# A chunked state-space and quantised-FFN kernel: a sixth GELU is issued ahead of the two square roots

## The chip, the cores and the metric

The kernel runs on the eight cores of one Trainium2 chip, four on each of two dies. Every core runs the same program on its own half of a sequence and exchanges nothing with the others. The metric is the device time in microseconds of the slowest core. Lines (L344) are lines of the kernel file.

## The reference

The input x is 4 x 8192 x 1024, float32. One pre-norm layer is computed: a diagonal linear recurrence with 64 states, then a feed-forward net whose weights are rounded to three values and whose activations are rounded to 8 bits per token.

```python
x = x + attn(layernorm(x))     # u = x @ W_in.T ; h = h*Abar + u*Bbar over 8192 steps ; (h*C) @ W_out.T
x = x + ffn(layernorm(x))
# ffn: h = gelu(bitlinear(x, w1)); bitlinear(h, w2);  w1: 4096 x 1024, w2: 1024 x 4096
# bitlinear: weights w / mean|w| rounded and clipped to -1..1;
#            activations x * 127 / max|x| of the token, rounded
```

## The kernel before

Each core has 4096 tokens of its own (`xo`) and, ahead of them, 4096 tokens (`xh`) whose recurrence only gives the starting state; a gate keeps or clears it. Tokens go in tiles of 128: `NCH` = 32 tiles of `xh`, then 32 of `xo`, `NIT` = 64 in all. The program is written by hand for each engine, with semaphores; there is no scheduler, and each engine does its instructions in the order in which they are written.

After a stage that reads, rounds and transposes the weights (`t1T`, `t2T` stay in SBUF), every engine runs a loop over `b`. A pass of that loop, called a block, works on several tiles at different stages:

- tile b+2: `ve_fa1a`, `ve_fa1b` (L568 to L579) take the mean and the mean square of x on VectorE, GpSimd's `gp_sq1` (L250) squaring it; `se_sqrt1` (L350) takes the root on ScalarE; `ve_fa2` (L587 to L591) normalises into `xn`.
- tile b+1: `te_fa` transposes `xn` and multiplies with `winT`; `ve_scan` (L524) is the recurrence; `se_hb` (L319) copies the state; `te_wout` (L753, L755) brings it back; `ve_fb1a` (L544, L546) adds x, which gives x2. Then `gp_sq2` (L240), `ve_fb1b` (L556 to L562), `se_sqrt2` (L344) and `ve_fb2` (L598 to L620) normalise x2 and round it into `k1s`.
- tile b of `xo`: `te_k1sT` transposes `k1s` into PSUM, `se_k1fm` (L326) copies it out.
- the tile before (`oi1` = b-NCH-1): `te_mm1` (L771) makes 8 groups g of 32 matmuls, groups in turn in the banks `pm1a` and `pm1b`; `se_gelu` (L337) takes each group into `h_sb`. `ve_back_a` takes the largest value (L634, after all 8 GELUs), which goes through TensorE and ScalarE (`te_btr` L810, L813, L816; `se_rowbc` L364, L367) to become a scale for each token, and rounds into `k2` (L657, L658, four times).
- the tile before that (`oi2` = b-NCH-2): `te_mm2` (L828), 32 tiles of two matmuls of 512 columns: tiles 0 to 23 ahead of `te_btr`, tiles 24 to 31 behind it; `ve_out` (L534) and a DMA write the result.

Group g of `te_mm1` may start once GELU g-2 has emptied its bank:

```python
if G >= 2:
    t.wait_ge(S["gelu"], G - 1)
```

ScalarE's order in a block is: `se_xnfm`, `se_hb`, GELUs 0 to 4, `se_sqrt2`, `se_sqrt1`, GELUs 5 to 7, `se_k1fm`, `se_rowbc`. GELU and square root use different activation tables, so a table load (1.28 us) precedes the first root and another precedes the next GELU. VectorE's order from the residual add on is: L544, L546, L549, `ve_fb1b`, `ve_fa1a`, `ve_fa1b`, `ve_fb2` (which waits for `se_sqrt2` at L598), `ve_fa2`, `ve_back_a`.

Of the kernel before, what the change touches and what calls it, by code (L numbers as in the profile page):

```python
# [45 lines left out]
def build_nc():  # L46
# [103 lines left out]
    with ExitStack() as ctx:  # L150
# [31 lines left out]
        def w_dma(eng, r, t):  # L182
            j = t - NWT
            _, si = P2_SLOT[j]
            i2 = si - len(P1_RING[r])
            if i2 < 2:
                eng.wait_ge(S["wa"], NP1)
            else:
                tp = P2_RING[r][i2 - 2]
                eng.wait_ge(S["q1"], tp + 1)  # L190
            eng.wait_ge(S[WSEM[r]], 16 * si)
            eng.dma_start(out=WSTG[r][i2 % 2],
                          in_=wtile(j)).then_inc(S[WSEM[r]], 16)
# [76 lines left out]
        def _(s):  # L270
# [46 lines left out]
            def se_hb(it):  # L317
                s.wait_ge(S["scan"], it + 1)
                s.copy(hb_s[:], h_s[it % 2][:])  # L319
                s.drain().then_inc(S["hb"], 1)  # L320

            def se_k1fm(oi):
                s.wait_ge(S["k1T"], oi + 1)
                if oi >= 1:
                    s.wait_ge(S["mm1"], 8 * oi)
                s.copy(k1fm[oi % 2][:], pT[:])  # L326
                s.drain().then_inc(S["k1fm_"], 1)
                s.drain().then_inc(S["pTe"], 1)

            def se_gelu(oi, g):  # L330
                s.wait_ge(S["mm1"], 8 * oi + g + 1)
                if g == 0 and oi >= 1:
                    s.wait_ge(S["k2_"], oi)
                if oi == 0 and g == 2:
                    s.wait_ge(S["q1"], NWT)
                bank = pm1a if g % 2 == 0 else pm1b
                s.activation(h_sb[:, g * 512:(g + 1) * 512], bank[:], AF.Gelu,  # L337
                             bias=0.0, scale=1.0)
                s.drain().then_inc(S["gelu"], 1)  # L339

            def se_sqrt2(it):
                oi = it - NCH
                s.wait_ge(S["sqr2q"], oi + 1)
                s.activation(TL["sqr2"][:], TL["vc2"][:], AF.Sqrt, bias=0.0,  # L344
                             scale=1.0)
                s.drain().then_inc(S["sqr2a"], 1)

            def se_sqrt1(it):
                s.wait_ge(S["sqr1q"], it + 1)
                s.activation(TL["sqr"][:], TL["vc"][:], AF.Sqrt, bias=0.0,  # L350
                             scale=1.0)
                s.drain().then_inc(S["sqr1a"], 1)

            def se_xnfm(it):
                s.wait_ge(S["xnT"], it + 1)
                if it >= 1:
                    s.wait_ge(S["umm"], it)
                s.copy(xnfm[it % 2][:], pT[:])  # L358
                s.drain().then_inc(S["xnfm_"], 1)  # L359
                s.drain().then_inc(S["pTe"], 1)  # L360

            def se_rowbc(oi):
                s.wait_ge(S["rowT"], oi + 1)
                s.copy(rowf[:], pmisc[0:1, 256:384])  # L364
                s.drain().then_inc(S["rowe"], 1)
                s.wait_ge(S["bcmm"], oi + 1)
                s.copy(sc2bc[:], pmisc[:, 384:512])  # L367
                s.drain().then_inc(S["bce"], 1)  # L368
# [4 lines left out]
            for b in range(NIT + 2):  # L373
                oi1 = b - NCH - 1
                has1 = 0 <= oi1 < NCH
                if b + 1 < NIT:
                    se_xnfm(b + 1)
                if NCH <= b + 1 < NIT:
                    se_hb(b + 1)
                if has1:  # L380
                    for g in range(0, 5):
                        se_gelu(oi1, g)
                if NCH <= b + 1 < NIT:
                    se_sqrt2(b + 1)
                if b + 2 < NIT:
                    se_sqrt1(b + 2)
                if has1:
                    for g in range(5, 8):
                        se_gelu(oi1, g)
                if 0 <= b - NCH < NCH:  # L390
                    se_k1fm(b - NCH)
                if has1:
                    se_rowbc(oi1)
# [496 lines left out]
```

## Time and profile before

| what | value |
|---|---|
| runs, slowest core | 2154.38 and 2181.16 us, median 2167.77 |
| profiled execution, its own time | 2148.4 us |
| its span, core 5, the slowest | 2146.9 us (cores 2131.7 to 2146.9) |
| busy, share of the span | VectorE 68%, TensorE 57%, ScalarE 21%, GpSimd 10% |
| mean granted TensorE clock, share of full | 0.952 to 0.957 by core |

The profile is one execution on the slowest core. Times in it count from the first instruction. A row of a timeline reads: start, duration, engine, line, operation, out<-in, how many are merged, and in brackets the idle time of the engine just before, with what ended it. TensorE's matmuls are pipelined and their ends are modelled; PEld are its weight loads, DVEq or ACTq the sequencer of an engine, "issue" a wait for nothing that the profile shows.

### The profile page before, as it was taken

How to read it: one execution, taken by the hardware profiler on the slowest of the kernel's cores; microseconds unless marked ns; L12 is line 12 of the kernel's file. 1: busy time of each engine (PE TensorE's matmuls, PEld its weight loads, DVE VectorE, ACT ScalarE, POOL GpSimd, SP SyncE). 2: the span in 40 equal slices, each digit the busy share in tenths (PEclk: the TensorE clock that was granted, in tenths of full speed). 3: DMA queues.
4: the chain of work that ended last, by engine and by line, in shares of the span. 5: the costliest groups of instructions: out<-in, count | busy, mean ns of one | idle time of the engine just before them, and what ended most of it. 6: DMA issues, size and time to landing. Idle time of an engine off the chain costs nothing.

```text
span 2146.9 us, 33812 instructions; the slowest of 8 cores (2131.7 to 2146.9 us)
## 1 busy us (share of the span) xinstructions
PE 1233.0 (57%) x12248; PEld 864.5 (40%) x12248; DVE 1449.5 (68%) x2155; ACT 444.2 (21%) x682; POOL 218.5 (10%) x164
## 2 busy tenths in 40 slices
PE   0002222221121146788788877888887788878887
PEld 0001112111111134565556555655654565556563
DVE  2665555555556557777777877777777777787753
ACT  0002222211111022222222222322222222222210
POOL 0000000112212110010001001100100010001000
PEclk9999999999999997999999999999999999999999
DMA  4974444211111100010001000000010010001000
GB/s 123 295 261 141 129 147 131 76 50 48 59 59 39 40 21 21 11 40 31 11 30 41 11 31 17 34 30 11 32 39 11 31 38 13 30 11 41 11 21 21
DMA packets 30825, 120.15 MB, mean 56 GB/s; under 512 B 3972, under 2 KB 3972, under 8 KB 28612
## 3 DMA queue, kind: packets, MB, share of 16 engines
q1 hardware_dynamic: 15428, 56.63, 8.1%
q0 software_dynamic: 9712, 38.28, 5.0%
q10 hardware_dynamic: 5520, 23.07, 3.5%
q8 instruction: 100, 1.64, 0.3%
q14 instruction: 65, 0.53, 0.1%
HBM read 101.19 MB, written 16.78 MB: 55 GB/s over the span
## 4 chain that ended last, share of the span: by engine, by line
DVE 45%; PE 18%; DMA 16%; issue 8%; DVEq 4%; ACT 4%; POOLq 4%; ACTq 1%; SPq 0%; POOL 0%
PE pout L828 9%; DMA vs<-w 8%; DVE vs L657 7%; DVE hred L634 6%; DVE k L658 5%; DMA xbT<-xh 4%; PE pm1b L771 4%; DMA xbT<-xo 3%; DVE TLblk L574 3%; POOLq L252 3%; DVE xn L591 2%; PE pm1a L771 2%; DVE vs L568 2%; DVE x L507 2%; DVE TLblk L577 2%
## 5 line engine op out<-in xcount | busy, mean ns | idle before, releaser
L828 PE MATMUL pout<-t2T,k 128*128 128x512 bf16 x2048 | 507.1, 411 | 7.8 <-DVEq L539 7.8
L828 PEld LDWEIGHTS pout<-t2T,k 128*128 128x128 bf16 x2048 | 210.9, 105 | 280.1 <-issue 81.9
L771 PE MATMUL pm1b<-k1fm,t1T 128*128 128x128 bf16 x4096 | 266.3, 226 | 67.1 <-ACTq L339 67.1
L771 PEld LDWEIGHTS pm1b<-k1fm,t1T 128*128 128x128 bf16 x4096 | 249.5, 102 | 71.4 <-issue 71.4
L771 PE MATMUL pm1a<-k1fm,t1T 128*128 128x128 bf16 x4096 | 254.1, 221 | 3.1 <-ACTq L339 3.1
L634 DVE TENSOR_REDUCE hred<-h_sb 128x128 f32<-128x4096 f32 x32 | 228.7, 7147 | 28.9 <-ACTq L339 23.1
L771 PEld LDWEIGHTS pm1a<-k1fm,t1T 128*128 128x128 bf16 x4096 | 236.9, 99 | 6.8 <-issue 3.7
L657 DVE TENSOR_TENSOR vs<-h_sb,sc2bc 128x1024 f32<-128x1024 f32 x128 | 156.9, 1226 | 79.6 <-ACTq L368 65.7
L791 PE MATMUL pT<-identb,xn 128*128 128x128 bf16 x512 | 53.5, 268 | 244.2 <-DVEq L593 244.2
L732 PE MATMUL pT<-identb,k 128*128 128x128 bf16 x512 | 64.7, 306 | 190.6 <-DVEq L511 190.6
L250 POOL TENSOR_TENSOR xn<-xbT 128x1024 f32<-128x1024 f32 x64 | 121.0, 1890 | 364.3 <-DMA xbT<-xh 219.6
L791 PEld LDWEIGHTS pT<-identb,xn 128*128 128x128 bf16 x512 | 42.7, 120 | 259.1 <-issue 252.5
L568 DVE TENSOR_SCALAR_CACHE_REDUCE vs<-xbT 128x1024 f32<-128x1024 f32 x64 | 78.1, 1220 | 89.5 <-DMA xbT<-xh 61.7
L732 PEld LDWEIGHTS pT<-identb,k 128*128 128x128 bf16 x512 | 49.5, 137 | 205.7 <-issue 205.7
L240 POOL TENSOR_TENSOR xn<-x 128x1024 f32<-128x1024 f32 x24 | 45.3, 1888 | 778.6 <-DVEq L548 778.6
L358 ACT COPY xnfm<-pT 128x1024 bf16<-128x1024 bf16 x64 | 64.8, 1012 | 266.9 <-PE pT L791 266.8
L337 ACT ACTIVATE h_sb<-pm1b 128x512 f32<-128x512 f32 x128 | 76.5, 597 | 181.6 <-PE pm1b L771 181.0
L658 DVE TENSOR_SCALAR k<-vs,TLblk 128x1024 bf16<-128x1024 f32 x128 | 104.0, 813 | 10.5 <-issue 0.4
L802 PE MATMUL pmisc<-xnfm,winT 128*64 128x128 bf16 x512 | 54.2, 270 | 97.7 <-ACTq L359 97.7
L574 DVE TENSOR_REDUCE TLblk<-xn 128x1 f32<-128x1024 f32 x64 | 78.1, 1220 | 33.7 <-POOLq L252 29.0
L337 ACT ACTIVATE h_sb<-pm1a 128x512 f32<-128x512 f32 x128 | 76.5, 597 | 109.8 <-PE pm1a L771 80.2
L802 PEld LDWEIGHTS pmisc<-xnfm,winT 128*64 128x64 bf16 x512 | 42.9, 142 | 110.3 <-issue 110.3
(153 smaller groups left out, 1225.9 us busy)
## 6 DMA issues: line engine op xcount, KB each, us to landing
xbT<-xh SPq DMA_DIRECT2D x16, 1024.0 KB, 5.0
xbT<-xo SPq DMA_DIRECT2D x16, 1024.0 KB, 5.1
out<-out_s POOLq DMA_DIRECT2D x32, 512.0 KB, 3.0
h_sb<-w SPq DMA_DIRECT2D x11, 1024.0 KB, 7.5
vs<-w ACTq DMA_DIRECT2D x11, 1024.0 KB, 7.6
vs<-w ACTq DMA_DIRECT2D x22, 512.0 KB, 3.6
h_sb<-w SPq DMA_DIRECT2D x21, 512.0 KB, 3.5
k<-w POOLq DMA_DIRECT2D x10, 1024.0 KB, 7.6
```

What stands on the lines that cost most here:

```text
L250: g.tensor_tensor(scr_sq[:], xb[it % 2][:], xb[it % 2][:], ALU.mult)
L337: s.activation(h_sb[:, g * 512:(g + 1) * 512], bank[:], AF.Gelu, bias=0.0, scale=1.0)
L568: v.tensor_scalar(vs2[:, 0:1024], xb[it % 2][:], 0.0, None, op0=ALU.add, op1=ALU.add, accum_out=TL["sm"][:, 0:1]); D_()
L574: v.tensor_reduce(TL["sq"][:, 0:1], scr_sq[:], AX.X, ALU.add)
L634: v.tensor_reduce(hred[:, 0:128], h3, AX.X, ALU.max, apply_absolute_value=True)
L657: v.tensor_tensor(vq, hs, bcb, ALU.mult); D_()
L658: v.tensor_scalar(k2[:, q * 1024:(q + 1) * 1024], vs2[:, 0:1024], TL["C_t"][:, 0:1], TL["nC_t"][:, 0:1], op0=ALU.add, op1=ALU.add); D_()
L732: ti = t.transpose(pT[:, f * 128:(f + 1) * 128], wqb[j % 2][:, f * 128:(f + 1) * 128], identb[:])
L771: ti = t.matmul(reg, t1T[:, k * 4096 + m * 128:k * 4096 + (m + 1) * 128], k1fm[oi % 2][:, k * 128:(k + 1) * 128], start=(k == 0), stop=(k ...
L791: ti = t.transpose(pT[:, f * 128:(f + 1) * 128], xn[it % 2][:, f * 128:(f + 1) * 128], identb[:])
L802: ti = t.matmul(pmisc[0:64, 0:128], winT[:, k * 64:(k + 1) * 64], xnfm[it % 2][:, k * 128:(k + 1) * 128], start=(k == 0), stop=(k == 7))
L828: ti = t.matmul(pout[:, d * 512:(d + 1) * 512], k2[:, hk * 128:(hk + 1) * 128], t2T[:, hk * 1024 + d * 512:hk * 1024 + d * 512 + 512], sta ...
```

## The change

GELU 5 moves ahead of the two square roots; GELUs 6 and 7 stay behind them. Nothing else is altered: no instruction is added or removed, and the orders of TensorE, VectorE, GpSimd and the DMA queues are as before.

```diff
                 if has1:
-                    for g in range(0, 5):
+                    for g in range(0, 6):
                         se_gelu(oi1, g)
                 if NCH <= b + 1 < NIT:
                     se_sqrt2(b + 1)
                 if b + 2 < NIT:
                     se_sqrt1(b + 2)
                 if has1:
-                    for g in range(5, 8):
-                        se_gelu(oi1, g)
+                    se_gelu(oi1, 6)
+                    se_gelu(oi1, 7)
                 if 0 <= b - NCH < NCH:
                     se_k1fm(b - NCH)
```

ScalarE in a steady block before, from its state copy (`hb_s`) to the copy of the transposed `k1s` (`k1fm`); the rows with `pm1a` or `pm1b` are GELUs 0 to 7, L344 and L350 the roots:

```order
L319 CAST hb_s<-h_s 64x128
L337 ACTIVATE h_sb<-pm1a 128x512
L337 ACTIVATE h_sb<-pm1b 128x512
L337 ACTIVATE h_sb<-pm1a 128x512
L337 ACTIVATE h_sb<-pm1b 128x512
L337 ACTIVATE h_sb<-pm1a 128x512
L344 ACTIVATE TLblk<-TLblk 128x1
L350 ACTIVATE TLblk<-TLblk 128x1
L337 ACTIVATE h_sb<-pm1b 128x512
L337 ACTIVATE h_sb<-pm1a 128x512
L337 ACTIVATE h_sb<-pm1b 128x512
L326 COPY k1fm<-pT 128x1024
```

And the same block now:

```order
L319 CAST hb_s<-h_s 64x128
L337 ACTIVATE h_sb<-pm1a 128x512
L337 ACTIVATE h_sb<-pm1b 128x512
L337 ACTIVATE h_sb<-pm1a 128x512
L337 ACTIVATE h_sb<-pm1b 128x512
L337 ACTIVATE h_sb<-pm1a 128x512
L337 ACTIVATE h_sb<-pm1b 128x512
L344 ACTIVATE TLblk<-TLblk 128x1
L350 ACTIVATE TLblk<-TLblk 128x1
L337 ACTIVATE h_sb<-pm1a 128x512
L337 ACTIVATE h_sb<-pm1b 128x512
L326 COPY k1fm<-pT 128x1024
```

The GELU of group 5 (third `pm1b` row) now stands ahead of both roots.

The last block in which a root stands among the GELUs (b = 62) has only `se_sqrt2`, since there is no further tile of x. Before:

```order
L337 ACTIVATE h_sb<-pm1a 128x512
L337 ACTIVATE h_sb<-pm1b 128x512
L337 ACTIVATE h_sb<-pm1a 128x512
L344 ACTIVATE TLblk<-TLblk 128x1
L337 ACTIVATE h_sb<-pm1b 128x512
L337 ACTIVATE h_sb<-pm1a 128x512
L337 ACTIVATE h_sb<-pm1b 128x512
```

Now:

```order
L337 ACTIVATE h_sb<-pm1b 128x512
L337 ACTIVATE h_sb<-pm1a 128x512
L337 ACTIVATE h_sb<-pm1b 128x512
L344 ACTIVATE TLblk<-TLblk 128x1
L337 ACTIVATE h_sb<-pm1a 128x512
L337 ACTIVATE h_sb<-pm1b 128x512
L326 COPY k1fm<-pT 128x1024
```

Here too one GELU, and its wait for `te_mm1`, has come between the fifth GELU and the root.

## Rows read from the trace of the kernel before

**Rows 1.** The page: span, and shares of the chain that ended last, by engine.
```profile
span 2146.9 us, 33812 instructions; the slowest of 8 cores (2131.7 to 2146.9 us)
...
DVE 45%; PE 18%; DMA 16%; issue 8%; DVEq 4%; ACT 4%; POOLq 4%; ACTq 1%; SPq 0%; POOL 0%
```

**Rows 2.** Timeline of VectorE in a block, to the next block's first L544.
```profile
1632.69 0.69 DVE L544 TENSOR_TENSOR x<-xbT,pssm 128x512 f32<-128x512 f32 x1 [0.19 <-issue]
...
1643.62 0.16 DVE L598 RECIPROCAL TLblk<-TLblk 128x1 f32<-128x1 f32 x1 [0.19 <-issue]
...
1651.32 7.16 DVE L634 TENSOR_REDUCE hred<-h_sb 128x128 f32<-128x4096 f32 x1 [0.19 <-issue]
...
1674.58 0.69 DVE L544 TENSOR_TENSOR vs<-xbT,pssm 128x512 f32<-128x512 f32 x1 [0.19 <-issue]
```

**Rows 3.** Timeline of ScalarE in that block: GELU 4, root L344, GELU 5.
```profile
1639.90 0.60 ACT L337 ACTIVATE h_sb<-pm1a 128x512 f32<-128x512 f32 x1 [1.19 <-PE pm1a L771]
1640.64 1.28 ACT L344 ACT_TABLE_LOAD   x1
1641.93 0.20 ACT L344 ACTIVATE TLblk<-TLblk 128x1 f32<-128x1 f32 x1
...
1645.19 0.60 ACT L337 ACTIVATE h_sb<-pm1b 128x512 f32<-128x512 f32 x1
```

**Rows 4.** Timeline of TensorE in that block: groups 5 and 7, `te_mm2`, `te_btr`, `te_wout`.
```profile
1639.64 1.95 PE L771 MATMUL pm1b<-k1fm,t1T 128*128 128x128 bf16 x32
...
1645.96 1.95 PE L771 MATMUL pm1b<-k1fm,t1T 128*128 128x128 bf16 x32 [2.58 <-ACTq L339]
...
1647.74 10.52 PE L828 MATMUL pout<-t2T,k 128*128 128x512 bf16 x48
...
1658.76 0.30 PE L810 MATMUL pmisc<-ident,hred 128*128 128x128 f32 x1 [0.49 <-DVEq L636]
...
1673.40 0.37 PE L753 MATMUL pssm<-woct,hb_s 64*128 64x512 bf16 x1 [1.84 <-ACTq L320]
```

**Rows 5.** Waits from 760 us on: total, times, longest; then L344's table loads.
```profile
DVE vs L657 <- ACTq L368: 65.7, 32, 2.6
...
DVE hred L634 <- ACTq L339: 23.1, 2, 12.2
...
DVE TLblk L598 <- ACTq L346: 6.9, 8, 3.9
...
L344 ACT ACT_TABLE_LOAD  x30: 1283/1283/1283, 796.1 to 2023.5; - x30
```

**Rows 6.** Timelines of VectorE and TensorE in a block that begins at 1759.86.
```profile
1778.32 7.16 DVE L634 TENSOR_REDUCE hred<-h_sb 128x128 f32<-128x4096 f32 x1 [0.19 <-issue]
...
1775.17 11.76 PE L828 MATMUL pout<-t2T,k 128*128 128x512 bf16 x48
1786.77 0.27 PE L810 MATMUL pmisc<-ident,hred 128*128 128x128 f32 x1
...
1801.60 0.58 PE L753 MATMUL pssm<-woct,hb_s 64*128 64x512 bf16 x1 [3.70 <-ACTq L320]
```

**Rows 7.** The block after it: VectorE, ScalarE, then busy times with clock (0.50).
```profile
1802.77 0.69 DVE L544 TENSOR_TENSOR x<-xbT,pssm 128x512 f32<-128x512 f32 x1 [0.19 <-PE pssm L755]
...
1813.91 0.17 DVE L598 RECIPROCAL TLblk<-TLblk 128x1 f32<-128x1 f32 x1 [0.39 <-ACTq L346]
...
1813.58 0.20 ACT L344 ACTIVATE TLblk<-TLblk 128x1 f32<-128x1 f32 x1
...
1801.60:1804.90 3.30, 3.30 (x25) 2.46 (x26) 2.97 (x5) 0.53 (x1) 0.60 (x1) 0.50 0.00 0
```

**Rows 8.** VectorE's L544 and L598 in the second and in the last of the 30 blocks.
```profile
829.41 0.69 DVE L544 TENSOR_TENSOR vs<-xbT,pssm 128x512 f32<-128x512 f32 x1 [1.81 <-PE pssm L755]
...
840.84 0.16 DVE L598 RECIPROCAL TLblk<-TLblk 128x1 f32<-128x1 f32 x1 [0.61 <-ACTq L346]
...
2015.56 0.69 DVE L544 TENSOR_TENSOR vs<-xbT,pssm 128x512 f32<-128x512 f32 x1 [0.19 <-issue]
...
2025.12 0.16 DVE L598 RECIPROCAL TLblk<-TLblk 128x1 f32<-128x1 f32 x1 [3.92 <-ACTq L346]
```

## The prediction

> **What bounds the kernel now.** I read the page first, then the chain that ended last, then one steady block engine by engine in the timelines, then the waits. A block is one pass of the loop over `b` while both tile pipelines run; there are 30 in which a `se_sqrt2` stands between the GELUs (b = 33 to 62; the 30 table loads before L344 count them, rows 5). The page's chain gives VectorE 45% of the span against TensorE's 18% and ScalarE's 4% [rows 1]. So ScalarE costs time only where VectorE or TensorE waits for it.
>
> In the block that starts at 1632.69 (VectorE's L544, the residual add) VectorE works nearly without a hole until the next L544 at 1674.58: a period of 41.89 us [rows 2]. Its chain is: tile b+1 statistics (L562 writes the variance that `se_sqrt2` needs), tile b+2 statistics (L579 does it for `se_sqrt1`), then L598, the reciprocal of the first root, 10.93 us after L544 [rows 2]. ScalarE runs GELU 4 at 1639.90, loads the square-root table at 1640.64, does the root L344 at 1641.93 and, with another load between, comes to GELU 5 at 1645.19 [rows 3]. VectorE wants that root only at 1643.62: L344 is over 1.5 us before, so part of that is slack. TensorE meanwhile has finished `te_mm1` group 5 (started 1639.64, 1.95 us) and group 6, and waits 2.58 us before group 7 at 1645.96, because group 7 needs GELU 5 done to reuse its bank. So the 24 tiles of `te_mm2` start at 1647.74, end at 1658.26, and the transpose L810 follows at 1658.76, with only 0.49 us of idle time ahead of it [rows 4]. Two engines are therefore almost tied at L810.
>
> **Part 1, the root comes one GELU later.** What is added ahead of L344 is one GELU and its wait for `te_mm1` group 5. That group ends at 1641.59 [rows 4], so GELU 5 can start near 1641.69, which is 1.79 us after GELU 4 (groups follow one another at that distance). All that stood 2.03 us behind GELU 4 (L344 at 1641.93 against 1639.90, rows 3) then stands 2.03 us behind GELU 5: L344 at 1643.72. From the start of L344 to L598, where VectorE really waits for it, is 0.33 us (1813.58 to 1813.91, rows 7). So L598 moves from 1643.62 to 1644.05, 11.36 us after L544 instead of 10.93: a loss of 0.43 us in an undisturbed block. L598 heads a chain without a gap (`ve_fb2`, `ve_fa2`, the reduce L634), so it counts whole. `se_sqrt1`, the copy L326 and the second table load also issue behind the added GELU; their input or reader is later than they are, and they cost nothing: after the change the whole ScalarE train, the last GELU included, ends over 1 us earlier than before, since GELUs 6 and 7 no longer wait for group 7. VectorE's reduce L634 needs all eight GELUs and has waited for them only 2 times [rows 5].
>
> Not every block is undisturbed. In every second one the x load sets the place of L598, at 10.7 to 12.0 us after L544, and where that is past 11.36 the loss is nil. I read L598 minus L544 in each of the 28 middle blocks, from the one that begins at 829.41 (11.43, rows 8) on, and raised it to 11.36 where it is less: 10.5 us (24 blocks pay, mostly 0.2 to 0.5; one, at 9.57, pays 1.79). The first block, where ScalarE starts behind, pays 1.3. In the last, at 2015.56, VectorE has nothing to do before the root and already waits 3.92 us for it, 9.56 us after its L544 [rows 8], so it pays the full 1.79. Sum of part 1: +13.6 us. Bounds: below, 0.43 x 15 + 1.79 = 8 us if odd blocks hide it all; above, 1.79 x 30 = 54 us if VectorE waited already everywhere. It waits in 8 blocks, 6.9 us in all [rows 5], so I stay with the block-wise sum.
>
> **Part 2, TensorE no longer waits for GELU 5.** Group 7 follows group 6 directly, so `te_mm2` starts about 2.7 us earlier. Where is that worth something? Only where L810 is held by `te_mm2` and not by L634. Rows 6 show such a block: L634 starts at 1778.32 and ends at 1785.48, but the 48 matmuls begin at 1775.17 and take 11.76 us, and L810 stands right behind them at 1786.77 (their ends are modelled); where VectorE leads, as in the block of rows 4, L810 comes 7.44 us after L634's start (1651.32, rows 2), here 8.45, so 1.0 us is lost. Of the 30 blocks 11 are such, with 0.6 to 1.0 us each, 9.9 us together. With `te_mm2` 2.7 us earlier all of them go: -9.9 us. Bounds: 0 and -9.9, and I take the whole since the lead is more than twice the largest lateness. What is late next there is L634 itself, so no more than this can be won.
>
> **Part 3, what the longer pause does to TensorE's clock.** TensorE's pause moves from before group 7 (2.58 us) to before L810, where 0.49 becomes about 0.49 + 2.7 + 0.4 = 3.6 us. The trace shows what such a pause does: after 3.70 us idle at L753 the granted clock of the next stretch is 0.50, the 1.2 GHz level, and at the same time group 1 of `te_mm1` is slow, so that the GELUs follow late: L344 comes 10.81 us after L544 instead of 9.24 [rows 6, 7]. The Trainium skill, "TensorE: Matmul & The Clock Gate", section "HAM oscillation — how this bites in real kernels", says that an engine which idles between bursts finds every next burst cold; the trace agrees as far as rows 7 go. Here that burst is the small chain L810, L813, L816 and the last 16 matmuls. The first makes VectorE's wait at L657 longer: 65.7 us in 32 times is 2.05 each, the longest 2.6 [rows 5]. Longest less mean bounds the extra at 0.55; I take 0.33, since the mean holds some slow ones already, in about 8 more blocks than now: +2.6 us (bounds 0 and 30 x 0.55 = 16). The 16 matmuls grow too, at most to twice their time at full clock, but VectorE needs them only at its fourth L657, so they stay hidden.
>
> Against this stands a gain: the long idle before L753 (3.70 against 1.84 us, rows 4 and 6) arises where those 16 matmuls ran at full clock, and that happens chiefly in blocks where L810 was late. With these gone it should be rarer. Seven of the 28 middle blocks now have a slow group 1; VectorE's slack hides nearly all of it today, but after the change there is no slack left and each costs 10.81 - 9.24 = 1.6 us. I keep 3: +4.8 us (bounds 0 and 12 x 1.6 = 19).
>
> **Sum.** 13.6 - 9.9 + 2.6 + 4.8 = +11 us. The profiled execution took 2148.4 us (span 2146.9 and 1.5 around it), so 2159.5. The runs shown are 2154.38 and 2181.16, median 2167.77, so the profiled one is the fastest of three; a typical run is some us above it, and I name 2162. Two per cent, 43 us, is about what a measurement of this kernel can tell from no change; the forecast is within it.
>
> The Trainium skill, "ScalarE: Activation LUTs", section "What ACT_TABLE_LOAD costs", puts a drain of some 1.38 us beside each 1283 ns load. By that the root would come 1.2 us later still and 30 blocks would lose another 37 us. The trace disagrees: GELU 4 ends at 1640.50, the load starts 0.14 us later and L344 directly behind it [rows 3].
>
> **Rivals.**
> *The pauses cancel fully.* No slow group 1 is left, the low clock at L810 costs nothing, and odd blocks hide half of part 1: 8 - 9.9 = about -2, some 2147 to 2152. For it: the 0.43 us is small and odd blocks have their own floor. Against: part 1 is paid by the even blocks with certainty. 16%.
>
> *Slower, by the clock.* The place is group 1 of `te_mm1`. If the pause before L753 leaves the clock low in about half of the blocks, each loses 1.6 us of VectorE time: 15 x 1.6 = 24 in place of 4.8, and with the small chain low in all blocks (10 in place of 2.6) the sum is 13.6 - 9.9 + 10 + 24 = +38, or 2186. It decides from the point where more than about 7 blocks are slow. For it: 7 of 28 are slow already, and the pause before L753 can be long because the clock came back early in the 16 matmuls. Against: a low clock at L810 makes these 16 matmuls longer, and so the pause after them shorter. 17%. With all 30 slow it is 13.6 - 9.9 + 10 + 48 = +62, 2.9%: 4%.
>
> *The lead of TensorE is worth more than I see*, over 2% faster: it needs 1.4 us a block, and no row shows more than 1.0 in 11 blocks. 1%.
>
> **How the numbers follow.** Forecast case 62%, 2152 to 2175. The range reaches to both neighbours: low 2146, high 2190. Faster by over 2%: 1%; slower by over 2%: 4%; within: 95%.
>
> **What would show it.** Right: L598 11.36 us or more after L544 in every block, waiting for L346 in more than 20 of them; no idle time of TensorE before group 7; `te_mm2` starting near 12.4 us after L544 rather than 15.0; L810 always 7.44 us behind L634's start, with about 3.6 us idle before it; the last 16 matmuls at 5 to 6.6 us. Wrong: L598 still at 10.93 (the GELU was not ready when I say), L810 still late somewhere, or L344 at 12.6 in many blocks, which is the slower rival.

## The result, and the profile after

The changed kernel takes 2173.12 us (median of 16 runs, 2165.86 to 2200.34), the kernel before 2150.43 us (median of 15 runs). The ratio is 1.0107, with a 95% interval of 1.008 to 1.0133: slower by about 23 us, less than 2%. The median of the first two runs of the kernel before, the only ones known when the prediction was made, was 2167.77 us, 17 us above that of all 15. Some executions of either kernel have a lower granted clock on all four cores of one die and are longer for it, so the ratios leave them out, the times of e1 and e5 are those of the two runs of four without it, and of the profile of e10 only cores 4 to 7 are compared.

The page of the changed kernel, its span and the shares of the chain that ended last:

```profile
span 2171.5 us, 33812 instructions; the slowest of 8 cores (2151.7 to 2171.5 us)
...
DVE 47%; PE 19%; DMA 15%; issue 8%; ACT 5%; DVEq 3%; POOLq 2%; ACTq 1%; SPq 0%; POOL 0%
```

Beside [rows 1] ScalarE has gone from 4% to 5% and VectorE from 45% to 47%. The waits from 760 us on (engine and line, what it waited for, total us, times, longest):

```profile
PE pmisc L810 <- DVEq L636: 121.4, 30, 13.9
...
DVE vs L657 <- ACTq L368: 75.6, 32, 2.7
...
DVE TLblk L598 <- ACTq L346: 29.7, 26, 5.7
...
DVE hred L634 <- ACTq L339: 21.5, 2, 10.9
```

Against [rows 5]: VectorE now waits for the first root (L598) 26 times instead of 8, and 10 us longer in all before its first L657. TensorE's wait for GELU 5 ahead of `te_mm1` group 7, 2.58 us in the block of [rows 4], is gone. Its pause is now at L810. One block in which VectorE waits for the root and not for the x load, first VectorE, then ScalarE, then TensorE:

```profile
1221.40 0.69 DVE L544 TENSOR_TENSOR x<-xbT,pssm 128x512 f32<-128x512 f32 x1 [0.19 <-issue]
...
1232.75 0.16 DVE L598 RECIPROCAL TLblk<-TLblk 128x1 f32<-128x1 f32 x1 [0.61 <-ACTq L346]
...
1240.45 7.07 DVE L634 TENSOR_REDUCE hred<-h_sb 128x128 f32<-128x4096 f32 x1 [0.19 <-issue]
...
1252.03 1.23 DVE L657 TENSOR_TENSOR vs<-h_sb,sc2bc 128x1024 f32<-128x1024 f32 x1 [2.37 <-ACTq L368]
...
1264.04 0.69 DVE L544 TENSOR_TENSOR x<-xbT,pssm 128x512 f32<-128x512 f32 x1 [0.19 <-issue]
```

```profile
1230.40 0.60 ACT L337 ACTIVATE h_sb<-pm1b 128x512 f32<-128x512 f32 x1 [1.19 <-PE pm1b L771]
1231.13 1.28 ACT L344 ACT_TABLE_LOAD   x1
1232.43 0.20 ACT L344 ACTIVATE TLblk<-TLblk 128x1 f32<-128x1 f32 x1
1232.79 0.20 ACT L350 ACTIVATE TLblk<-TLblk 128x1 f32<-128x1 f32 x1 [0.16 <-issue]
```

```profile
1231.92 1.95 PE L771 MATMUL pm1b<-k1fm,t1T 128*128 128x128 bf16 x32
1233.71 10.52 PE L828 MATMUL pout<-t2T,k 128*128 128x512 bf16 x48
1247.81 0.45 PE L810 MATMUL pmisc<-ident,hred 128*128 128x128 f32 x1 [3.58 <-DVEq L636]
1249.84 0.37 PE L813 MATMUL pmisc<-ident,TLblk 128*1 128x128 f32 x1 [1.58 <-DVEq L648]
1250.72 0.76 PE L816 MATMUL pmisc<-rowf,ones1f 1*128 1x128 f32 x2 [0.51 <-ACTq L365]
1251.41 6.28 PE L828 MATMUL pout<-t2T,k 128*128 128x512 bf16 x16
```

L598 stands 11.35 us after L544; `te_mm2` starts 12.31 us after it, 2.7 us sooner than in [rows 4]; L810 waits 3.58 us and follows L634's start by 7.36 us. But L810 itself takes 0.45 us in place of 0.30, L813 0.37 and the pair L816 0.76, and L657 comes 4.22 us behind L810. The granted clock says why (windows of the same core: length, then busy times of TensorE, its weight loads, VectorE, ScalarE and GpSimd with counts, then the clock, the DMA share and GB/s):

```profile
1247.80:1252.10 4.30, 2.20 (x6) 1.02 (x7) 1.05 (x6) 0.52 (x2) 0.00 (x0) 0.50 0.00 0
```

For the comparisons below I read, in the timelines of all eight cores, the 28 middle blocks (the second to the last but one of the 30) and took means. "Late L810" is its distance from L634's start beyond 7.44 us.

| kernel | period | L544 to L598 | late L810 | L810 to L657 | idle before L753 | blocks with L598 over 12.5, of 28 |
|---|---|---|---|---|---|---|
| before | 42.36 | 11.08 | 0.24 | 3.79 | 1.85 | 0 or 1 by core |
| changed | 43.08 | 11.70 | -0.08 | 4.21 | 1.25 | 3 to 8 |

All columns but the last are in us. Period +0.72 us = 0.62 (root) - 0.32 (L810) + 0.42 (L810 to L657). Over 28 blocks that is 20 us. On seven of the eight cores the first of the 30 has L598 1.0 us later than before (11.83 against 10.83 after L544) and the last 1.8 us (11.36 against 9.57), and with these 2.8 us the sum is the 23 us measured.

A "slow block" below is one with L598 over 12.5 us. It follows from a slow group 1 of `te_mm1`, but isn't quite the same: a group 1 of over 2.5 us (1.95 at full clock) is found in 76 of the 224 blocks of the kernel before, where VectorE's slack hides it, and in 36 of the changed kernel, 3 to 7 by core. In the changed kernel L598 stands at 13.18 us in these 36 and at 11.42 in the others.

### The profile page after: what moved, and what is told of

It reads as the page before. It is cut to its first block, busy times and chain, and to the rows that moved or that the text cites. A ratio compares the mean times of both kernels' runs of the same rounds, so it can differ in the third digit from the quotient of the medians.

```text
span 2171.5 us, 33812 instructions; the slowest of 8 cores (2151.7 to 2171.5 us)
## 1 busy us (share of the span) xinstructions
PE 1243.6 (57%) x12248; PEld 860.2 (40%) x12248; DVE 1447.1 (67%) x2155; ACT 444.0 (20%) x682; POOL 218.1 (10%) x164
## 3 DMA queue, kind: packets, MB, share of 16 engines
q8 instruction: 100, 1.64, 0.3%
## 4 chain that ended last, share of the span: by engine, by line
DVE 47%; PE 19%; DMA 15%; issue 8%; ACT 5%; DVEq 3%; POOLq 2%; ACTq 1%; SPq 0%; POOL 0%
DVE hred L634 10%; DMA vs<-w 8%; DVE vs L657 7%; PE pm1b L771 7%; PE pm1a L771 5%; DVE k L658 5%; DMA xbT<-xh 4%; DVE xn L591 2%; DVE TLblk L574 2%; POOLq L252 2%; PE pout L828 2%; DMA xbT<-xo 2%; DVE TLblk L607 2%; DVE x L507 2%; DVE x L505 1%
## 5 line engine op out<-in xcount | busy, mean ns | idle before, releaser
L828 PE MATMUL pout<-t2T,k 128*128 128x512 bf16 x2048 | 522.2, 420 | 6.1 <-DVEq L539 6.1
L771 PE MATMUL pm1b<-k1fm,t1T 128*128 128x128 bf16 x4096 | 255.0, 221 | 0.0
L634 DVE TENSOR_REDUCE hred<-h_sb 128x128 f32<-128x4096 f32 x32 | 226.4, 7075 | 27.3 <-ACTq L339 21.5
L771 PEld LDWEIGHTS pm1b<-k1fm,t1T 128*128 128x128 bf16 x4096 | 239.2, 99 | 0.0
L657 DVE TENSOR_TENSOR vs<-h_sb,sc2bc 128x1024 f32<-128x1024 f32 x128 | 156.9, 1226 | 89.5 <-ACTq L368 75.6
L658 DVE TENSOR_SCALAR k<-vs,TLblk 128x1024 bf16<-128x1024 f32 x128 | 104.0, 812 | 10.5 <-issue 0.4
L364 ACT COPY rowf<-pmisc 1x128 f32<-1x128 f32 x32 | 8.1, 254 | 421.4 <-PE pmisc L813 421.4
```

The costliest lines, as they stand in the source:

```text
L634: v.tensor_reduce(hred[:, 0:128], h3, AX.X, ALU.max, apply_absolute_value=True)
L657: v.tensor_tensor(vq, hs, bcb, ALU.mult); D_()
L658: v.tensor_scalar(k2[:, q * 1024:(q + 1) * 1024], vs2[:, 0:1024], TL["C_t"][:, 0:1], TL["nC_t"][:, 0:1], op0=ALU.add, op1=ALU.add); D_()
L771: ti = t.matmul(reg, t1T[:, k * 4096 + m * 128:k * 4096 + (m + 1) * 128], k1fm[oi % 2][:, k * 128:(k + 1) * 128], start=(k == 0), stop=(k ...
L828: ti = t.matmul(pout[:, d * 512:(d + 1) * 512], k2[:, hk * 128:(hk + 1) * 128], t2T[:, hk * 1024 + d * 512:hk * 1024 + d * 512 + 512], sta ...
```

## The experiments

The theory has two parts: the root is now the thing VectorE waits for, and TensorE's clock follows its pauses, so that moving a pause changes what runs at 1.2 GHz. The rivals are that the root still has slack, or that the slow stretches are no matter of the clock. To keep TensorE busy I filled pauses with matmuls whose result nobody reads (`te_keep`); the kernels do the full computation besides. They write to the bank `pssm`, and wait first, by `x2_`, until the residual add has read it.

**e1: fill ahead of L810 and inside `te_btr`, in the changed kernel** (pieces of the edit, not in the order of the file).

```diff
+            def te_keep(n, x2n=0):
+                if x2n > 0:
+                    t.wait_ge(S["x2_"], x2n)
+                for _ in range(n):
+                    t.matmul(pssm[:, 0:512], t2T[:, 0:128], t1T[:, 0:512],
+                             start=True, stop=True)
...
                     te_mm2(oi2, range(16, 24))
+                if has1 and has2 and b + 1 < NIT:
+                    te_keep(12, b + 2 - NCH)
...
+                if 1 <= oi < NCH - 2:
+                    te_keep(6, oi + 3)
                 t.wait_ge(S["sc2_"], oi + 1)
...
+                if 1 <= oi < NCH - 2:
+                    te_keep(1)
                 t.wait_ge(S["rowe"], oi + 1)
```

> The changed kernel, with 12 idle-filling matmuls of 512 columns (into the pssm bank, never read) ahead of L810, 6 between L810 and L813 and 1 between L813 and L816. Clock theory (the longer pause lowers TensorE's clock at L810 in every block): VectorE's wait before its first L657 falls from 2.36 us mean back to about 1.96, the last 16 matmuls of te_mm2 take 3.6 us, but then the pause before L753 grows to some 3.4 us, group 1 of te_mm1 is slow in nearly all blocks and L598 comes near 12.9 us after L544: in sum 12 us won, 40 lost, about 1.3% over the changed kernel, 2195 to 2205 us. Rival (the longer wait at L657 has another cause, such as ScalarE): it stays at 2.3 us or more while the granted clock there is full, and the time is that of the changed kernel, 2173.

Measured: 2192.14 and 2192.23 us, 19 us over the changed kernel and 3 us below the range expected. L810 to L657 is 3.71 us, the last 16 matmuls take 3.63, the idle time before L753 is 3.38, and L598 comes 12.88 us after L544, with 23 or 24 of 28 blocks over 12.5; period 43.82. A block of it, TensorE and then VectorE:

```profile
1221.55 0.58 PE L753 MATMUL pssm<-woct,hb_s 64*128 64x512 bf16 x1 [3.33 <-ACTq L320]
...
1223.32 3.62 PE L771 MATMUL pm1b<-k1fm,t1T 128*128 128x128 bf16 x32
1226.73 2.19 PE L771 MATMUL pm1a<-k1fm,t1T 128*128 128x128 bf16 x32
1228.76 1.95 PE L771 MATMUL pm1b<-k1fm,t1T 128*128 128x128 bf16 x32
...
1251.86 0.30 PE L810 MATMUL pmisc<-ident,hred 128*128 128x128 f32 x1 [1.05 <-DVEq L636]
...
1254.91 3.63 PE L832 MATMUL pout<-t2T,k 128*128 128x512 bf16 x16
```

```profile
1222.72 0.69 DVE L544 TENSOR_TENSOR x<-xbT,pssm 128x512 f32<-128x512 f32 x1 [0.19 <-PE pssm L755]
...
1236.73 0.16 DVE L598 RECIPROCAL TLblk<-TLblk 128x1 f32<-128x1 f32 x1 [3.27 <-ACTq L346]
...
1255.53 1.23 DVE L657 TENSOR_TENSOR vs<-h_sb,sc2bc 128x1024 f32<-128x1024 f32 x1 [1.96 <-ACTq L368]
```

The same block from L753 on and in the last 16 matmuls, in the columns of the window above; the clock is 0.50 in the one and 1.00 in the other:

```profile
1221.60:1225.00 3.40, 3.40 (x26) 2.57 (x27) 3.07 (x5) 0.48 (x1) 0.75 (x1) 0.50 0.00 0
1254.90:1258.50 3.60, 3.60 (x20) 1.70 (x20) 2.75 (x3) 0.27 (x1) 0.00 (x0) 1.00 0.02 5
```

Group 1 of `te_mm1` takes 3.62 us instead of 1.95 after the pause before L753, and every GELU and the root come later by that. So the low clock at `te_btr` costs 0.50 us a block (4.21 against 3.71) and at the same time shortens the pause before L753, by stretching the 16 matmuls in front of it. Curing the one without the other made the kernel slower, as expected, though by 19 us and not by the 28 of its sum: 23.4 blocks in place of 4.8 are slow, and they lose 1.18 us a block in the mean over all 28, from which 0.50 won before L657 goes off.

**e2: the same, with 10 more ahead of L753.**

```diff
                         if wout_it is not None:
+                            te_keep(10, wout_it - NCH)
                             te_wout(wout_it)
```

> As e1, and 10 more filling matmuls ahead of L753. Clock theory: full clock at L810 and in group 1 of te_mm1, L598 11.36 us after L544 in nearly all blocks, wait before L657 1.96 us; against the changed kernel -0.41 x 28 and -4 x 1.6, so 2153 to 2158 us, 1.000 to 1.004 of the kernel before. What is left over an undisturbed kernel is then the late root alone. Rival: if the slow blocks come from something other than the clock, L598 at 12.9 stays in 3 or 4 blocks, and the time stays above 2165.

Measured: 2157.52 us, ratio to the kernel before 1.0032 (1.0004 to 1.006). L598 at 11.43, L810 to L657 3.71, period 42.37, at most one slow block by core; a group 1 of over 2.5 us is left in 1 of 224 blocks, against 186 in e1. Of the 23 us of the change 16 are gone with nothing altered but filling. The rival falls.

**e3: the kernel before, filled ahead of group 7, inside `te_btr` and ahead of L753.** The edits inside `te_btr` and ahead of L753 are those of e1 and e2; the new one is

```diff
+                    if g == 7 and wout_it is not None:
+                        te_keep(8, wout_it - NCH + 1)
                     if G >= 2:
                         t.wait_ge(S["gelu"], G - 1)
```

> The kernel before, with 8 filling matmuls ahead of group 7, 6 and 1 inside te_btr and 10 ahead of L753. Clock theory: no late L810, no slow group 1, wait before L657 1.96 us, L598 10.93 us after L544; against the kernel before -6.6, -3.6 and -3.9 us, so about 0.9935 of it, 2136 to 2140 us. Rival (L810 is late because te_mm2 starts late, whatever the clock): L810 is still late in 6 to 10 blocks and the ratio is 0.997 or more.

Measured: 2140.86 us, ratio 0.9962 (0.9948 to 0.9976): faster than both kernels, by less than expected. Late L810 0.00, L598 at 10.96, L810 to L657 3.71, period 41.92, all as expected; the blocks alone would give 12 us, the time shows 8 to 10. The first of the 30 blocks begins later in this profile, at 781.9 to 792.3 us by core against 772.6 to 787.4 in the kernel before. Why is open.

e2 and e3 differ in the place of the root and GELU 5 and in where the pause ahead of L810 or group 7 is filled, with the mean granted clock at 0.99 in both. Their periods are 42.37 and 41.92: the root's delay alone is worth 0.45 us a block, where the prediction had 0.43 for a block without a wait for x and 10.5 / 28 = 0.38 in the mean. One block of each, VectorE, of e2 and then e3:

```profile
1215.87 0.69 DVE L544 TENSOR_TENSOR x<-xbT,pssm 128x512 f32<-128x512 f32 x1 [0.19 <-issue]
...
1227.23 0.16 DVE L598 RECIPROCAL TLblk<-TLblk 128x1 f32<-128x1 f32 x1 [0.62 <-ACTq L346]
```

```profile
1218.90 0.16 DVE L598 RECIPROCAL TLblk<-TLblk 128x1 f32<-128x1 f32 x1 [0.19 <-issue]
1226.59 7.14 DVE L634 TENSOR_REDUCE hred<-h_sb 128x128 f32<-128x4096 f32 x1 [0.19 <-issue]
1237.69 1.23 DVE L657 TENSOR_TENSOR vs<-h_sb,sc2bc 128x1024 f32<-128x1024 f32 x1 [1.96 <-ACTq L368]
```

In e2 L598 waits for the root at 11.36; in e3 the engine comes to it without a wait.

**e4: seven GELUs ahead of the roots.**

```diff
-                    for g in range(0, 6):
+                    for g in range(0, 7):
                         se_gelu(oi1, g)
...
-                    se_gelu(oi1, 6)
                     se_gelu(oi1, 7)
```

> The changed kernel with one more GELU (6) ahead of the roots, so seven before and one behind. Root theory: L598 comes 1.79 us later still, near 13.15 us after L544, in 30 blocks: +50 us or so over the changed kernel, 2220 to 2228 us. Rival (the loss of the change is all of the clock, the root has slack): L598 moves but the next block's L544 does not, and the time stays within 5 us of 2173.

Measured: 2218.21 us, ratio 1.0329 (1.0301 to 1.0357), 45 us over the changed kernel and 2 us below the range expected. L544 to L598 is 13.34 us (11.70 + 1.64) and the period 44.74 (43.08 + 1.66): once the root is what VectorE waits for, the further GELU counts nearly whole. The waits of VectorE for it there (L597 is L598 of the other kernels):

```profile
DVE TLblk L597 <- ACTq L346: 83.4, 30, 7.5
```

It is under 1.79 a block since in the changed kernel some blocks already stood past 11.36 for another reason: the x load, or a slow group 1, of which this kernel has 21 in 224 blocks and the changed one 36.

**e5: the kernel before with only four GELUs ahead of the roots, the opposite move.**

```diff
-                    for g in range(0, 5):
+                    for g in range(0, 4):
...
-                    for g in range(5, 8):
+                    for g in range(4, 8):
```

> The kernel before with GELU 4 moved behind the two roots (four before, four behind), the move opposite to the change. If TensorE's lead were worth only what it gave in the change (9.9 us), this would cost about as much: 2160 us. By the rows of before it costs more: group 6 then waits for GELU 4 and starts some 4.5 us late, te_mm2 starts near 17 us after L544 in place of 15.0, L810 is 1.5 us late in every block at full clock and 3 to 4 us where that pause lowers the clock; L598 wins no more than 0.2 us. So 2200 to 2260 us, every L810 late, and the wait before L657 near 1.96 us, since no pause stands ahead of L810.

Measured: 2204.76 and 2214.88 us, the second being the profiled one; ratio 1.0287 (1.0237 to 1.0338). L598 wins 0.13 us, but L810 is late by 1.88 us in the mean, in all 28 blocks, and L634 starts 0.68 us later behind L598, since it waits for the last GELU. Period 44.47. Here are TensorE's group 6, which waits for GELU 4 and then runs at a granted clock of 0.52 (1250.2 to 1253.5), and VectorE's L634:

```profile
1250.14 3.48 PE L771 MATMUL pm1a<-k1fm,t1T 128*128 128x128 bf16 x32 [2.74 <-ACTq L339]
1253.46 1.95 PE L771 MATMUL pm1b<-k1fm,t1T 128*128 128x128 bf16 x32
```

```profile
1256.24 7.16 DVE L634 TENSOR_REDUCE hred<-h_sb 128x128 f32<-128x4096 f32 x1 [0.94 <-ACTq L339]
```

L810 to L657 is 3.71, and no pause is ahead of L810. So of the splits 4, 5, 6 and 7 that were run, five is the best: one less and TensorE and ScalarE set L810, one more and the root sets L598.

**e7: the changed kernel with only the 12 filling matmuls ahead of L810.**

> The changed kernel with only the 12 filling matmuls ahead of L810, none inside te_btr. Clock theory: the pause there is again near 0.9 us as in the kernel before, so the start of L657 behind L810 returns from 4.21 to about 3.8 us, the last 16 matmuls to about 5 us; slow groups 1 return to some 9 of 28 blocks, now at 1.6 us each. In sum some 5 us under the changed kernel, 2160 to 2172 us. Rival (the 0.42 us comes of what happens inside te_btr, not ahead of it): it stays at 4.2.

Measured: 2165.36 us, ratio 1.0088 (1.0059 to 1.0116). L810 to L657 is 3.90 us in place of 4.21 and the period 42.87. So 0.31 of the 0.42 us came from the pause ahead of L810. The slow blocks did not become more frequent (3 to 8, as in the changed kernel, where I had expected 9) and the last 16 matmuls took 5.60 us in the mean, where I had expected 5 and the changed kernel has 5.65: the clock still falls inside `te_btr` in most blocks, and the pause before L753 stays short (1.39 us).

**e8: the changed kernel with only the 10 ahead of L753.**

> The changed kernel with only the 10 filling matmuls ahead of L753. Clock theory: the slow groups 1 go (3 to 8 blocks by core), L598 11.43 us after L544 in the mean, while L657 stays at 4.2 us behind L810; 0.27 x 28 = 8 us less than the changed kernel, 2163 to 2168 us. It can fall short where the 10 matmuls themselves run at the low clock and delay L753, whose pause is only 1.25 us. Rival (slow groups come from elsewhere): no change, 2173.

Measured: 2203.62 us, a miss: no block of any core has L598 over 12.5 or a slow group 1, as the clock theory wants, but the filling lasts longer than the pause. L753 comes 16.64 us behind L810 where it was 15.07, and VectorE now waits for it at L544; period 44.34. TensorE there (L841 is the filling):

```profile
1620.92 1.96 PE L771 MATMUL pm1a<-k1fm,t1T 128*128 128x128 bf16 x32
1622.71 2.32 PE L841 MATMUL pssm<-t1T,t2T 128*128 128x512 bf16 x10
1624.97 0.39 PE L753 MATMUL pssm<-woct,hb_s 64*128 64x512 bf16 x1
```

**e10: the same with 4.**

> The changed kernel with 4 filling matmuls ahead of L753, 0.9 us at full clock, where the 10 before took 2.3 us and held L753 back by 1.57 us. If the pause of 1.25 us before L753 covers them and the clock is the cause of the slow groups 1: L753 stays near 15.1 us behind L810, most of the 3 to 8 slow blocks go, L598 falls from 11.70 to 11.45 us in the mean, 4 to 8 us less than the changed kernel, 2165 to 2169 us. If the slow groups have another cause: L598 at 11.7 and 2173 us; where the last 16 matmuls run at the low clock the 4 may still cost some 0.3 us a block, which would eat the gain.

Measured: 2168.41 us, ratio 1.0082 (1.0052 to 1.0111). Cores 4 to 7 have one slow block each, where the changed kernel has 4 to 8 on these cores; L598 stands at 11.53 against 11.76, where 11.45 was expected, and the period is 42.90 against 43.14. Cores 0 to 3 have 16 blocks over 12.5, ten of them on core 2, but only one slow group 1 each; in the other nine of core 2 group 1 takes 2.27 or 2.28 us, and the granted clock, looked at in one of them (962 to 964), is 0.81. The whole time differs from that of the changed kernel by less than the intervals, so e10 supports the cause by its blocks and not by its time. For the slow blocks e1, e2 and e8 are the main evidence.

**e9: the kernel before with only the 8 ahead of group 7** (the edit shown at e3).

> The kernel before with only 8 filling matmuls ahead of group 7. Clock theory: te_mm2 starts where it did (15.0 us after L544) yet L810 is late in no block or one, so 0.24 x 28 = 7 us are won there; against this the pauses at te_btr lower the clock more often, as in the changed kernel, and L657 comes a little later. 2143 to 2149 us. Rival (L810 is late because te_mm2 starts late, so only moving GELU 5 cures it): 6 to 10 late blocks as before, and no gain.

Measured: 2142.78 us, ratio 0.9962 (0.9941 to 0.9983). No L810 is late, on any core (-0.00 in the mean against 0.24), though `te_mm2` hardly starts earlier: 15.27 us after L544 in the mean against 15.58, and the 0.3 us are group 7's own shorter time:

```profile
1223.09 1.95 PE L773 MATMUL pm1b<-k1fm,t1T 128*128 128x128 bf16 x32 [0.85 <-ACTq L339]
1224.88 10.52 PE L830 MATMUL pout<-t2T,k 128*128 128x512 bf16 x48
1235.89 0.30 PE L812 MATMUL pmisc<-ident,hred 128*128 128x128 f32 x1 [0.49 <-DVEq L636]
```

Group 7 still waits for GELU 5, but the pause is 0.85 us and group 7 and the 48 matmuls run at full clock. In [rows 6] the same 48 took 11.76 us. The windows of these 48 matmuls, in e9 and in [rows 6], and of group 7 of [rows 6], with granted clocks of 1.00, 0.89 and 0.81 in the mean of each:

```profile
1224.90:1235.30 10.40, 10.40 (x51) 4.58 (x48) 9.57 (x7) 1.61 (x2) 0.00 (x0) 1.00 0.01 2
1775.20:1786.70 11.50, 11.50 (x50) 5.04 (x49) 9.45 (x7) 1.61 (x2) 0.00 (x0) 0.89 0.01 2
1772.90:1775.10 2.20, 2.14 (x32) 2.17 (x33) 1.82 (x6) 0.60 (x1) 0.00 (x0) 0.81 0.00 0
```

The kernel before shows the same without any filling: of its 224 blocks 60 have a late L810, and group 7 takes 2.36 to 3.55 us in every one of them and 1.95 in all of the other 164. So L810 was late because of the clock after the pause, which lengthens group 7 and the 48 matmuls; an earlier start of `te_mm2` was not needed. The pause before group 7 was 2.24 to 3.92 us in the 60 and 1.31 to 3.14 in the 164 (2.41 in the block of [rows 6], 2.58 in that of [rows 4]), so its length alone does not decide whether the clock falls; what else does was not tried. L810 to L657 stayed at 3.82, and the period is 42.11.

**e11: the kernel of e3 again, in more rounds.**

> The kernel of e3 once more, to hold it against the kernel before in more rounds: 0.994 to 0.998 of it, 2138 to 2143 us. If its gain was chance, the interval takes in 1.

Measured: ratio 0.9969 (0.9942 to 0.9997), 2149.24 us (12 runs) beside 2149.8 for the kernel before (23 runs). The ratio is in the range expected and its interval ends just short of 1, but the time is 6 us above the 2138 to 2143 expected, and the two medians are only 0.6 us apart. The gain repeats in the blocks, whose period is again 41.92; on the whole time it is weakly shown here.

The kernels side by side, in the columns of the first table, with L810 to L753 in place of the idle time; the changed kernel has 15.07 there and the kernel before 14.66:

| kernel | period | L544 to L598 | late L810 | L810 to L657 | L810 to L753 | slow blocks by core |
|---|---|---|---|---|---|---|
| e1 | 43.82 | 12.88 | -0.02 | 3.71 | 14.58 | 23 or 24 |
| e2 | 42.37 | 11.43 | -0.02 | 3.71 | 14.57 | 0 or 1 |
| e3 | 41.92 | 10.96 | 0.00 | 3.71 | 14.57 | 0 |
| e4 | 44.74 | 13.34 | -0.12 | 4.26 | 15.13 | all over 12.5 |
| e5 | 44.47 | 10.95 | 1.88 | 3.71 | 14.57 | 0 |
| e7 | 42.87 | 11.74 | -0.02 | 3.90 | 14.76 | 3 to 8 |
| e8 | 44.34 | 11.85 | -0.08 | 4.27 | 16.64 | 0 |
| e9 | 42.11 | 11.05 | 0.00 | 3.82 | 14.68 | 0 or 1 |
| e10, all cores | 43.01 | 11.67 | -0.08 | 4.17 | 15.10 | 1 to 3, one core 10 |
| e10, cores 4 to 7 | 42.90 | 11.53 | -0.08 | 4.20 | 15.11 | 1 |

## Why the prediction was right or wrong

**Wrong: the size, and by it the side on which the number stood.** Forecast was +11 us on the profiled execution, measured is 1.07% of 2150, 23 us. The number itself, 2162, was built on the profiled run (2148.4 + 11, and 2.5 for a typical run), but stood below the median of the two runs shown, 2167.77, so that against it the forecast reads as 0.3% faster; against the 2150.43 of all 15 runs it is 12 us slower. The measured 2173.12 lies within the range of 2146 to 2190.

**The step that failed is in part 3**, "About 8 more blocks than now", +2.6 us. The low clock at `te_btr` came in every block: all 28 on all eight cores stand over 3.8 us between L810 and L657, and the mean went from 3.79 to 4.21, so 0.42 x 28 = 12 us. The pause of 3.6 us was worked out correctly (3.58 measured), and the same paragraph cited a 3.70 us pause after which the clock was low. I should have applied it to every block; instead I counted a few more. The 0.33 us for each was also small, against 4.21 - 3.71 = 0.50 where filling takes the low clock away (e2). It was taken between zero and a bound read off VectorE's wait at L657, but VectorE's own wait for L810 grows too: L638 starts 0.50 us behind L810 in the changed kernel and 0.41 in e2.

Term by term the forecast was 13.6 - 9.9 + 2.6 + 4.8 = 11 us. Measured are 9.5 for the root in the middle blocks with a fast group 1 (10.5 forecast), 2.8 in the first and the last block (3.1), -9 at L810 (-9.9), 12 for the small chain (2.6) and 7.9 for the slow groups (4.8), together 23. Of the 12 us that the forecast was short, 9 are the small chain and 3 the slow groups.

**Part 1 was right.** A block without a wait for x has L598 at 11.36, and e2 against e3 gives 0.45 us in the mean. VectorE waits for L346 26 times; "more than 20" was asked. e4 confirms that the root has no slack left. The loss from L598 in the middle blocks is 0.62 x 28 = 17 us: the 4.5 blocks by core with a slow group 1 give 4.5 x (13.18 - 11.42) = 7.9, the rest is (11.42 - 11.08) x 28 = 9.5.

**Part 2 was right in size and missed the reason.** The forecast 9.9 us were core 5's, the one with most late blocks; over all cores the gain is 0.32 x 28 = 9 us, of which 0.24 are the lateness and 0.08 a shorter L634. But e9 shows that the lead of 2.7 us was not needed: the lateness went as soon as group 7 and `te_mm2` ran at full clock. The rows had it already, 11.76 us for the 48 matmuls in [rows 6] against 10.52 in [rows 4], and part 2 did not ask why. The change took away pause and late start together, at the price of a pause elsewhere.

**Slow groups 1.** I kept 3 of 28; the profile shows 3 to 7 by core, 4.5 in the mean (3 to 8 blocks over 12.5 us), and with 1.76 us each that is 7.9 us and not 4.8. Their cause is shown by e1 (pause of 3.4 us before L753, slow in 23 or 24 blocks) and e2 (filled, none or one). The argument that a low clock at L810 shields L753 is shown as well: idle before L753 went from 1.85 to 1.25 us with the change, and rose to 3.38 in e1.

**The drain of some 1.38 us beside a table load** that the Trainium skill, "ScalarE: Activation LUTs", section "What ACT_TABLE_LOAD costs", gives again does not appear: in the block shown L344 starts 0.02 us after its load of 1.28 us ends, and the load 0.13 us after the GELU.

**Of the rivals** the full cancelling falls. The slower one, "by the clock", named the right cause, and its term for the small chain in all blocks (10 in place of 2.6) was nearly what happened (12), without its 15 slow blocks.

## What to carry to other kernels

A wait that is moved on TensorE is also a pause that is moved, and the clock belongs to the pause: before crediting a lead, look at which matmuls will stand behind the new pause and whether VectorE waits for them. Where two engines are nearly tied at one instruction, ask first whether one of them is slow by its clock; filling its pause (e9, ratio 0.9962) won there nearly what reordering won (0.24 us a block of 0.32), without the later root and the new pause. And a root or other small value that feeds the bound engine has only the slack that its row shows; here the fifth GELU ahead of it was the last that fitted.

## What the runs showed that I had not expected

Two low-clock stretches hold each other in check more strongly than the prediction had it: with full clock at `te_btr` and nothing done about the pause before L753, the kernel became 19 us slower (e1, 2192 against 2173) though its blocks won 0.50 us at L657 in the mean. And L634, a VectorE instruction of fixed shape, took 7.07 us in the changed kernel and 7.16 in [rows 2], 7.14 in e3; it is shorter where TensorE pauses during it. Why was not tried.
